# Attention over heads: the probabilities transposed by VectorE in 32x32 blocks

**Profile.** How to read it: one execution, slowest core, us unless ns; L and a number is a source line. 1 busy time by engine, 2 the same in 40 slices (tenths; PEclk the granted TensorE clock), 3 DMA queues, 4 the chain that set the end, 5 groups by cost and what they waited for, 6 DMA issues and landing times.

```text
span 634.3 us, 9870 instructions; the slowest of 8 cores (631.6 to 634.3 us)
## 1 busy us (share of the span) xinstructions
PE 606.1 (96%) x3468; PEld 304.6 (48%) x3468; DVE 407.9 (64%) x685; ACT 266.6 (42%) x491; POOL 34.7 (5%) x68
## 2 busy tenths in 40 slices
PE   6768999999999999999999999999999999999993
PEld 6634444444444444444444455555555444444442
DVE  3745888777778768761001346787787654888557
ACT  2763333443333344330010465767877422653331
POOL 0000100000100100001120000000000000000000
PEclk9999999999999999999999999999999999999998
DMA  8997899889999999758996672384433494062313
GB/s 236 261 217 221 139 237 219 174 190 195 190 230 185 228 232 194 177 102 150 154 157 102 120 168 78 101 246 121 133 94 61 157 285 136 30 196 106 102 66 133
DMA packets 54114, 103.48 MB, mean 163 GB/s; under 512 B 35633, under 2 KB 35633, under 8 KB 50225
## 3 DMA queue, kind: packets, MB, share of 16 engines
q0 software_dynamic: 9216, 33.56, 33.4%
q1 hardware_dynamic: 42674, 60.90, 31.7%
q10 hardware_dynamic: 2176, 8.39, 3.9%
HBM read 111.21 MB, written 16.79 MB: 202 GB/s over the span
## 4 chain that ended last, share of the span: by engine, by line
PE 89%; DMA 6%; DVE 2%; issue 1%; SPq 1%; ACT 1%; DVEq 0%; ACTq 0%
PE pF L832 50%; PE pF L937 17%; PE pF L914 17%; DMA xbuf<-x_att 6%; PE pF L871 1%; PE pF L895 1%; PE pH L881 1%; PE pF L872 1%; SPq L219 1%; PE pF L956 1%; PE pF L850 1%; DVE cols L514 0%; DVE xr L640 0%; DVEq L214 0%; DVE xr L807 0%
## 5 line engine op out<-in xcount | busy, mean ns | idle before, releaser
L832 PE MATMUL pF<-aT,wqb 128*128 128x512 bf16 x1504 | 327.1, 379 | 5.0 <-DMA wqb<-wqkv 5.0
L832 PEld LDWEIGHTS pF<-aT,wqb 128*128 128x128 bf16 x1504 | 146.4, 98 | 179.3 <-issue 5.4
L914 PE MATMUL pF<-wpq,qT 128*128 128x512 bf16 x512 | 119.6, 379 | 0.0
L937 PE MATMUL pF<-kq,xqT 128*128 128x512 bf16 x496 | 107.2, 379 | 1.2 <-DVE xr L640 1.2
L937 PEld LDWEIGHTS pF<-kq,xqT 128*128 128x128 bf16 x496 | 48.5, 98 | 59.9 <-issue 1.7
L914 PEld LDWEIGHTS pF<-wpq,qT 128*128 128x128 bf16 x512 | 47.8, 98 | 47.2
L385 ACT ACTIVATE wkz<-wkf 128x2048 f32<-128x2048 f32 x16 | 59.1, 3691 | 21.0 <-DVE wkf L607 21.0
L395 ACT ACTIVATE Ebuf<-pF,cols 128x128 bf16<-128x128 f32 x128 | 45.4, 368 | 24.6 <-DVE cols L621 24.5
L541 DVE CAST vT<-pF 128x512 bf16<-128x512 f32 x16 | 11.0, 689 | 62.7 <-PE pF L832 62.7
L685 DVE SCALAR_TENSOR_TENSOR tt<-pF,cols,bqb 128x512 f32<-128x512 f32 x31 | 23.2, 749 | 33.0 <-PE pF L937 33.0
L320 POOL DMA_DIRECT2D wqb<-wqkv x48 | 26.0, 543 | 298.7 <-PE pF L832 244.0
(11 more groups left out here) (79 smaller groups left out, 533.4 us busy)
## 6 DMA issues: line engine op xcount, KB each, us to landing
wqb<-wqkv POOLq DMA_DIRECT2D x48, 512.0 KB, 8.1
wkf<-wk SPq DMA_DIRECT2D x16, 1024.0 KB, 8.4
xbuf<-x_att SPq DMA_DIRECT2D x8, 1024.0 KB, 19.9
kq_spill<-kqr SPq DMA_DIRECT2D x16, 512.0 KB, 5.9
wpq<-wp POOLq DMA_DIRECT2D x16, 512.0 KB, 9.6
xr<-x_res ACTq DMA_DIRECT2D x8, 1024.0 KB, 6.7
kq<-kq_spill SPq DMA_DIRECT2D x4, 2048.0 KB, 11.1
out<-xr SPq DMA_DIRECT2D x7, 1024.0 KB, 4.2
```

The costliest lines, as they stand in the source:

```text
L832: mm = tn.matmul(pF[QBANK[j]][:, :], wqb[e % NW][:, 128 * c:128 * (c + 1)], aT[:, 8192 * h + 512 * c: 8192 * h + 512 * (c + 1)], start=(c ...
L914: mm = tn.matmul(pF[SLOTB[f % 3]][:, :], sT[:, 2048 * b + 128 * m: 2048 * b + 128 * (m + 1)], wpq[u][:, 512 * m:512 * (m + 1)], start=(m = ...
L937: mm = tn.matmul(pF[y % 4][:, :], xqT[:, 2048 * k + 128 * c: 2048 * k + 128 * (c + 1)], w[:, c, :, :], start=(c == 0), stop=(c == NC - 1))
```

**Timings so far.**

- time, median of 3 runs: 634.65 us
- lowest of the runs: 634.57 us
- span of the profiled execution, slowest core: 634.3 us (cores 631.6 to 634.3 us)
- granted TensorE clock, core by core: 0.990 to 0.993 of full
- TensorE matmul busy: 606.1 us, 96%
- VectorE busy: 407.9 us, 64%
- ScalarE busy: 266.6 us, 42%
- chain that ended last: PE 89%, DMA 6%, DVE 2%

**Computes.**

```python
x = x + attn(layernorm(x), w_qkv, w_proj)
x = x + ffn(layernorm(x), kernel, bias)

def attn(x, w_qkv, w_proj):
    qkv = (x @ w_qkv.T).reshape(B, N, 3, H, hd)
    q, k, v = qkv[:, :, 0], qkv[:, :, 1], qkv[:, :, 2]
    att = softmax(einsum('bnid,bnjd->bnij', q, k) * hd**-0.5)   # 16 x 16 per token
    out = einsum('bnij,bnjd->bnid', att, v)
    return out.transpose(0, 2, 1, 3).reshape(B, N, D) @ w_proj.T

def ffn(x, kernel, bias):          # fake_quant: 8 bits, scale from the largest value
    y = fake_quant(x) @ fake_quant(kernel) + fake_quant(bias)
    return fake_quant(relu(y))
```

**Change tried.** VectorE transposes the whole 128x512 tile of probabilities in one instruction, in blocks of 32x32, from Ebuf straight to aTT; TensorE's four transposes and ScalarE's copy go. So that the blocks off the diagonal hold only zeros, the order within a tile of 128 is changed from (16 heads x 8 tokens) to (4 x 16 heads x 2 tokens): the evictions of q, k and v write in that order, and the mask and the order of the residual's rows follow on the host.

```diff
     def qkv_dst(e, h):
         T = (qT, kT, vT)[e // 16]
-        return T.rearrange("p (x i t) -> p i x t", x=128, i=16, t=8)[
-            :, e % 16, 64 * h:64 * h + 64, :]
+        return T.rearrange("p (x i t) -> p i x t", x=512, i=16, t=2)[
+            :, e % 16, 256 * h:256 * h + 256, :]
 
     def qkv_src(j):
-        return pF[QBANK[j]][:, :].rearrange("p (x t) -> p x t", x=64, t=8)
+        return pF[QBANK[j]][:, :].rearrange("p (x t) -> p x t", x=256, t=2)
...
             def exps(g):
                 s.wait_ge(S_("vMx"), g + 1)
                 if g >= 2:
-                    s.wait_ge(S_("tA"), g - 1)
+                    s.wait_ge(S_("vTr"), g - 1)
...
-            def att_evac(g):
-                s.wait_ge(S_("tA"), g + 1)
-                if g >= 2:
-                    s.wait_ge(S_("tO"), g - 1)
-                inc(s.copy(aTT[g % 2][:, :], pH[g % 2][:, 0:512]), "sAT")
...
-                if 1 <= sl and sl - 1 < NG:
-                    att_evac(sl - 1)
...
+            def a_transp(g):
+                v.wait_ge(S_("vNm"), g + 1)
+                if g >= 2:
+                    v.wait_ge(S_("tO"), g - 1)
+                inc(v.transpose(aTT[g % 2][:, :], Ebuf[g % 2][:, :]), "vTr")
...
             for sl in range(NS + 1):
                 if sl < NG:
                     row_max(sl)
+                if 1 <= sl <= NG:
+                    a_transp(sl - 1)
...
-            def a_transp(g):
-                tn.wait_ge(S_("vNm"), g + 1)
-                if g >= 2:
-                    tn.wait_ge(S_("sAT"), g - 1)
-                for j in range(4):
-                    tr = tn.transpose(pH[g % 2][:, 128 * j:128 * (j + 1)],
-                                      Ebuf[g % 2][:, 128 * j:128 * (j + 1)],
-                                      ident[:, :])
-                inc(tr, "tA")
-
             def av(g):
-                tn.wait_ge(S_("sAT"), g + 1)
+                tn.wait_ge(S_("vTr"), g + 1)
...
-                    if half == 0 and 1 <= sl <= NG:
-                        a_transp(sl - 1)
...
-    for t in range(8):
-        m[t::8, t::8] = 0.0
+    tok = 2 * (np.arange(128) // 32) + np.arange(128) % 2
+    m[tok[:, None] == tok[None, :]] = 0.0
...
-        rows = (a16[None, :, None] * 512 + 64 * k + 8 * a8[:, None, None]
-                + a8[None, None, :]).reshape(-1)
+        rows = (a16[None, None, :, None] * 512 + 64 * k
+                + 8 * a8[:, None, None, None] + 2 * a4[None, :, None, None]
+                + a2[None, None, None, :]).reshape(-1)
```

More of the change, by code:

```diff
@@ L1025, in _host_inputs @@
     m = np.full((128, 128), -1e30, dtype=np.float32)
-    for t in range(8):
-        m[t::8, t::8] = 0.0
+    tok = 2 * (np.arange(128) // 32) + np.arange(128) % 2
+    m[tok[:, None] == tok[None, :]] = 0.0
     neg = m.astype(BF)
+    a2 = np.arange(2)
+    a4 = np.arange(4)
     a8 = np.arange(8)
```

**Estimate beforehand.** TensorE bounds the attention stretch; dropping its transposes gains 7.0 us, but VectorE then sets the pace in 22 slots. With 2.2 us from early slots and about 1 from catching up, about 3 us stays: 631.5 us, range 627.5 to 637.5.

**After the run.** Run time went down by 0.61%.

| | before | after |
|---|---|---|
| median of 4 runs each | 635.18 us | 631.00 us |
| ratio after to before, 95% interval | | 0.9939 (0.9924 to 0.9954) |
| span of the profiled execution, slowest core | 634.3 us | 630.5 us |
| cores of that execution | 631.6 to 634.3 us | 626.6 to 630.5 us |
| stretch from the first scores to the first ffn matmul, median of 8 cores | 161.16 us | 156.84 us |

The kernel got faster by 0.6%: the ratio is worth 3.9 us (2.9 to 4.8). The lower four lines, read core by core from the timelines, say where: only the attention stretch has changed, by 4.32 us, and it is the same on every core to 0.03 us. Some 350 us before it and 120 us behind it have kept their length.

What follows compares the result with a forecast made beforehand.

Steps and rivals of the forecast that it cites:

- a transpose costs TensorE what it delays the next matmul, 0.22 us per four, not the 0.39 us of busy time: In each attention slot TensorE's four transposes cost 0.22 us, not 0.39; removing them in 32 slots gains 7.0 us.
- VectorE's transpose takes 0.71 us, from two shorter f32 ones: On VectorE, each slot's added 128x512 transpose takes 0.71 us, extended from f32 ones of 312 and 445 ns.
- VectorE then needs 4.3 to 4.4 us per slot and sets the pace near that of before: Over 22 slots, VectorE needs 4.3 to 4.4 us against TensorE's 4.13: between 1.3 us gained and 1.1 lost.
- about 1 us stays won because VectorE can end the stretch behind and catch up: At the attention stretch's end, VectorE may finish behind and catch up after the softmax: about 1 us more kept.
- the writes in runs of 2 elements cost nothing: Evictions of q, k and v write runs of 2 elements in place of 8: no change expected.

**Why the prediction was right.**

It forecast 631.5 us and the kernel took 631.0; the gain was put at 3 us and is 3.9 (2.9 to 4.8) by the ratio, 4.3 in the stretch from the first scores to the first ffn matmul.

**The main cause.** The kernel got faster because TensorE, which sets the end, no longer does four transposes in each of 32 slots (a slot is 16 matmuls of the projection with one group of attention). Each slot went from 4.35 to 4.12 us. That stretch went from 161.16 to 156.84 us. With VectorE's transposes left out as well the kernel took 627.95 us and the stretch 154.40; with them kept and VectorE relieved of other work (three quarters of the layer norm's statistics left out) it took 627.34 us and the stretch 154.01. That is the whole 32 x 0.22 = 7.1 us. The change itself reached 156.84, because VectorE's work per slot, with the transpose, is 4.39 us against TensorE's 4.12: it falls behind, and from slot 21 on TensorE stalls for 2.8 us in all.

**Step: a transpose costs TensorE what it delays the next matmul, 0.22 us per four, not the 0.39 us of busy time.** Right. By busy time the 32 slots would have been worth 12.5 us; without a stall they are worth 7.1.

**Step: VectorE's transpose takes 0.71 us, from two shorter f32 ones.** Right: 702 ns.

**Step: VectorE then needs 4.3 to 4.4 us per slot and sets the pace near that of before.** The sum is right, 4.39 us, and it is VectorE's own pace: from slot 13 to 31 it has no gap over 0.11 us. The terms are right only together, which is luck. The forecast took 4.29 us of busy time and up to 0.1 of small gaps; the trace has 4.07 of busy time, because the record of a transpose overlaps its neighbours' (busy time grew by 0.49 us per slot and not by 0.71), and 0.32 of small gaps. VectorE sets the pace from slot 13 on, when the maxima of the layer norm have joined, and not from slot 10: the forecast's excess was 22 slots of about 0.21 us, 4.7 us, and the measured one is 18 slots of 0.27, 4.86 us. That these two agree is luck too. With the transpose doubled the kernel took 642.94 us: VectorE's slots 13 to 31 went from 4.39 to 5.01 us, and the stretch grew by 12.1 us.

**Step: about 1 us stays won because VectorE can end the stretch behind and catch up.** This is the term that was mis-sized: VectorE's lag behind TensorE grew by 1.99 us between slots 13 and 31. It did catch up, for the first ffn matmul waits 1.16 us for VectorE, as it did before (1.19). The forecast's own account, 7.0 less 4.7 plus 1, is 3.3; the measured one is 7.1 less 4.86 of excess plus 1.99 of lag, about 4.3. From slot 13 to slot 20 TensorE ran at full pace while VectorE slipped from 1.20 to 4.37 us behind; the code allows it by its two buffers between the engines and its waits on groups one and two back. How much of the excess becomes stall and how much stays lag may also hang on ScalarE, which puts 1.5 us of layer norm work ahead of the copy that TensorE waits for in slot 30; no run changed that order.

**Step: the writes in runs of 2 elements cost nothing.** Right: with the new order alone the kernel took 634.80 us, against 634.82 for the kernel before.

**What was not foreseen.** The costs of the two halves do not add. VectorE's transposes alone, with TensorE's kept, made the stretch 1.3 us longer; beside the faster TensorE the same transposes cost 2.4 us. And the wait of the product with v for ScalarE's copy, which the trace names, is not the cause: with a second PSUM bank for that product the kernel took 631.44 us, and the stall came 2.14 us long at the projection's wait for the copy.

**What to carry to other kernels.**

Work moved from the engine that sets the pace to one with idle time is to be counted per stage: new work per slot against the new, shorter slot, with the small gaps between dependent instructions in it. Where the receiver comes out slightly over, the loss is (excess per slot) x (slots) less the lag that the buffers hide, and both are read from the starts of paired instructions on the two engines. The wait that a stall is named after may only pass on the lag: here taking one such wait away gained nothing, and less work on the engine that is behind took all the stalls away. Whether that engine has too much work, or waits in a chain itself, shows in its own gaps.

**What the runs showed of the hardware.**

VectorE's transpose of 128x512 bf16 takes 702 ns, about as long as its row maxima, normalisation and statistics on 128x512 (687 to 694 ns), and in the stream the next instruction starts 0.62 us after it; four transposes on TensorE within a stream of matmuls take 0.22 us, 55 ns each, at full clock.

A wait of TensorE can cost more than itself. With a second PSUM bank for the product with v, all eight cores had the same wait of 2.14 us at the same place. On three cores the clock stayed at full and the stretch was 156.84 us; on five it fell to 0.50 (1.2 GHz), the matmuls of 128x128 went from 55 to 108 ns apart, and the stretch from the first scores to the first ffn matmul was 158.50 us. In the kernel after, where the longest wait was 1.2 us, the granted clock from 362 to 512 us is 1.00. What a low clock costs depends on who sets the pace: with VectorE's transposes doubled, the clock fell to 0.50 for a few us once or twice on each core, and the six cores on which it fell only while VectorE was behind have stretches within 0.03 us of each other. The Trainium skill ("TensorE: Matmul & The Clock Gate", section "Why this matters for your kernels") advises against long idle gaps between bursts of matmuls, since the clock may then go back to half; the trace agrees, and shows it for a gap as short as 2.14 us, on some cores and not on others.
